# Moving the key and record loads of a graph kernel's gather stages to ScalarE's DMA queue, two rounds ahead

### Which function is being tuned?

```python
edge_index = stack([src, dst])
h = max(layernorm(x), 0)
x = x + attention_layers(h)        # 3 layers
h = max(layernorm(x), 0)
x = x + gin_layers(h, edge_attr)   # 3 layers
# attention layer: h = x @ W; e = leaky(s[src] + d[dst]); softmax of e over the edges of one dst;
#   x = x + sigmoid(sum over edges and self loop of alpha * h[src] + b)
# gin layer: agg = segment_sum(x[neighbour] joined with (or plus) edge features, other end) ;
#   h = relu(bn(agg @ w1 + b1)) @ w2 + b2
```

### Which lines change?

The loads of keys and records leave SP's program. ACT issues them, on its own DMA queue: the first two rounds ahead of the stage, and then, in round `i`, those of round `i+2` into the buffers that round `i` has just used, behind the copy of `hLS` (L1181) and a wait for the masks of round `i` (`h_m`). On DVE `gather_index(i + 1)` moves from the head of round `i` to behind the masks of round `i`. In the second passes of layers 1 and 2, SP's wait for the gathered records and their store move from the head of its round to the end. A new semaphore `s_rs` tells ACT that all records are stored.

```diff
+                def records_out(i, s, h, m=m):
                     if m and inside(i - 1):
                         sp.wait_ge(r_g[1 - s], 64 * ((m - 1) * RS[1 - s] + h + (s - 1) // 2 + 1))
                         sp.sem_inc(s_gate, 1)
                         sp.dma_start(rs_d[...], RG[:, 1 - s, :, :]...).then_inc(r_st[1 - s], 16)
...
                 def p2_round(i, rr, h, ...):
                     record_parts(i, s, h)
...
+                    records_out(i, s, h)
...
                 def h_round(i, s, n, m=m):          # SP
                         totals_out(m, i - 1, 1 - s)
-                    if not isinstance(i, int) or i < R - 1:
-                        key_load(m, i + 1, 1 - s)
-                        if m == 0:
-                            record_load(i + 1, 1 - s)
...
-                    record_load(0, 0)
-                key_load(m, 0, 0)
+                    sp.sem_inc(s_rs, 1)
...
+            act.wait_ge(s_dclr, 1)
+            act.wait_ge(s_rs, 1)
             for m in range(M):
+                if m:
+                    for k in range(2):
+                        act.wait_ge(e_st[k], 16 * (NA * m + 1))
+                        act.wait_ge(e_se[k], 16 * (NA + 1))
+                for k in range(2):
+                    if m == 0:
+                        record_load(k, k)
+                    key_load(k, k)
                 def h_round(i, s, n, m=m):          # ACT
                     act.wait_ge(h_lp, r + 1)
                     act.copy(hLS[:, s, 0:AW[m]], ...).then_inc(h_ls, 1)
+                    if not isinstance(i, int) or i < R - 2:
+                        act.wait_ge(h_m, r + 1)
+                        act.sem_inc(s_gate, 1)
+                        if m == 0:
+                            record_load(i + 2, s)
+                        key_load(i + 2, s)
...
                 def h_round(i, s, n, m=m, ...):     # DVE
-                    if not isinstance(i, int) or i < R - 1:
-                        gather_index(i + 1, 1 - s, n + s)
                     v.wait_ge(h_kb[s], 16 * (m * RS[s] + n + 1))
...
                     v.scalar_tensor_tensor(out=hIN[s][0:U + 1, :, :], ...).then_inc(h_m, 1)
+                    if not isinstance(i, int) or i < R - 1:
+                        gather_index(i + 1, 1 - s, n + s)
```

More of the change, by code:

```diff
@@ L175, in gnn_program @@
         s_prep, s_setup, s_pe, s_dclr = [sem(n) for n in ["s_prep", "s_setup", "s_pe", "s_dclr"]]
+        s_rs = sem("s_rs")
         s_v = sem("s_v")
@@ L634, in record_parts, with p2_round @@
                                      RG[:, 1 - s, :, :].rearrange("p u w -> p (u w)")).then_inc(r_st[1 - s], 16)
-                def p2_round(i, rr, h, m=m, record_parts=record_parts):
+                def p2_round(i, rr, h, m=m, record_parts=record_parts, records_out=records_out):
                     s, r = rr % 2, m * R + i
@@ L677, in _ @@
                 p_rounds(sp, p2_round)
[L680 to L690, removed]
             def g_load(i, b):
@@ L1174, in _, with key_load, record_load @@
                 p_rounds(act, p2_round)
-            for m in range(M):
+            def key_load(i, s):
+                act.dma_start(hKB[:, s, :, :].rearrange("p u e -> p (u e)"),
+                              skey_d[bass.ds(i * (U * P), U * P)].rearrange("(o n) -> o n", o=1)
+                              .to_broadcast([P, U * P])).then_inc(h_kb[s], 16)
+            def record_load(i, s):
+                act.dma_start(hRB[:, s, :, :].rearrange("p u w -> p (u w)"), rs_d[bass.ds(i * P, P), :]
+                              ).then_inc(h_rb[s], 16)
+            act.wait_ge(s_dclr, 1)
+            act.wait_ge(s_rs, 1)
+            for m in range(M):
+                if m:
[6 more added lines that the diff above has]
+                    key_load(k, k)
                 def h_round(i, s, n, m=m):
```

### What did one profiled run look like?

One profiled execution on the slowest core, in us unless ns is written; L12 is line 12 of the kernel. 1 busy time (PEld: TensorE's weight loads), 2 busy tenths in 40 slices (PEclk: granted clock), 3 DMA queues, 4 the chain that ended last, 5 costly groups with the idle time before them and its releaser, 6 DMA issues.

```text
span 11465.2 us, 167530 instructions
## 1 busy us (share of the span) xinstructions
PE 7428.5 (65%) x38956; PEld 5343.6 (47%) x38956; DVE 5067.7 (44%) x21687; ACT 4222.4 (37%) x8737; POOL 6391.0 (56%) x6557
## 2 busy tenths in 40 slices
PE   5666666780055510444443343799999899998999
PEld 3333333770055510444422222566666577665667
DVE  5666666894555531444422222444322223222444
ACT  5666665440022200333322222466511455211444
POOL 5666665677666677566632222672166672466760
PEclk8777777995577755677755555899966899766999
DMA  4555554665533355333333433786533787434997
GB/s 148 176 174 178 174 174 163 182 190 198 194 110 111 113 171 198 110 119 119 115 125 123 129 122 126 231 268 204 156 116 116 225 278 222 138 120 152 319 309 245
DMA packets 1525690, 1960.66 MB, mean 171 GB/s; under 512 B 240186, under 2 KB 977768, under 8 KB 1519146
## 3 DMA queue, kind: packets, MB, share of 16 engines
q1 hardware_dynamic: 1320244, 1567.25, 41.7%
q0 software_dynamic: 196784, 388.68, 11.7%
q10 hardware_dynamic: 8390, 2.21, 0.1%
HBM read 1046.92 MB, written 943.93 MB: 174 GB/s over the span
## 4 chain that ended last, share of the span: by engine, by line
PE 37%; issue 9%; DMA 9%; POOL 9%; DVE 3%; SPq 3%; ACT 3%; DVEq 0%; POOLq 0%; ACTq 0%
PE ps L1541 8%; PE ps L1528 8%; PE ps L1480 4%; PE ps L1500 3%; POOL bXs L942 3%; PE ps L1499 3%; POOL aT L1029 2%; DMA hRB<-rs_d 2%; PE ps L1529 2%; DMA eET<-eaT_d 2%; ACT aYG L1205 2%; PE ps L1446 2%; PE ps L1518 2%; PE ps L1447 1%; POOL y_d L967 1%
## 5 line engine op out<-in xcount | busy, mean ns | idle before, releaser
L1029 POOL DMA_INDIRECT aT<-x_d,hGI x784 | 818.3, 1044 | 1243.3 <-DMA x_d<-aH 766.7
L1059 POOL DMA_INDIRECT agg_d<-aYG,fOI x1176 | 1204.0, 1024 | 461.1 <-issue 321.3
L1528 PE MATMUL ps<-aS,W1X 128*128 128x512 f32 x2352 | 1220.2, 600 | 47.0 <-DMA eET<-eaT_d 45.9
L1480 PE MATMUL ps<-aT,hLM 128*9 128x128 f32 (+1 forms) x2352 | 536.5, 419 | 1011.1 <-DVE aH L2242 442.4
L1229 ACT ACTIVATE aT<-ps,BNT,BNS 128x512 f32<-128x512 f32 x1176 | 905.9, 774 | 657.7 <-PE ps L1529 638.2
L1541 PE MATMUL ps<-W,aT 128*128 128x128 f32 x9408 | 1108.4, 276 | 36.8 <-ACT aS L1223 36.8
L1541 PEld LDWEIGHTS ps<-W,aT 128*128 128x128 f32 x9408 | 1073.5, 192 | 60.9 <-ACT aS L1223 59.2
L1288 PE MATMUL ps<-aT,W 128*128 128x512 f32 x1176 | 834.3, 816 | 391.2 <-DVE aT L1707 391.1
L1029 POOL DMA_INDIRECT aT<-gc_d,hGI x392 | 423.2, 1080 | 1033.6 <-DVE hGI L2217 924.8
L942 POOL DMA_INDIRECT bXs<-x_d,bGI x784 | 792.3, 1011 | 250.8 <-issue 227.0
L1480 PEld LDWEIGHTS ps<-aT,hLM 128*9 128x9 f32 x2352 | 298.7, 132 | 1222.2 <-DVE aH L2242 422.6
(11 more groups left out here) (356 smaller groups left out, 18313.3 us busy)
## 6 DMA issues: line engine op xcount, KB each, us to landing
x_d<-aO SPq DMA_DIRECT2D x392, 256.0 KB
x_d<-aH SPq DMA_DIRECT2D x392, 256.0 KB
msg_d<-bXs SPq DMA_DIRECT2D x147, 512.0 KB, 2.7
bXs<-msg_d SPq DMA_DIRECT2D x147, 512.0 KB
bXd<-skey_d SPq DMA_DIRECT2D x147, 512.0 KB, 5.3
aX<-y_d SPq DMA_DIRECT2D x292, 256.0 KB, 3.3
agg_d<-zeros SPq DMA_DIRECT2D x197, 290.0 KB
agg_d<-zeros SPq DMA_DIRECT2D x197, 256.0 KB, 3.6
```

The lines of the kernel that those rows point to most:

```text
L1029: pool.indirect_dma_start(hX[:, s, u, 0:C], None, gin_in[m], bass.IndirectOffsetOnAxis(ap=hGI[:, s, u:u + 1], axis=0), bounds_check=n_last ...
L1059: pool.indirect_dma_start(agg_d[m], bass.IndirectOffsetOnAxis(ap=fOI[:, s, u:u + 1], axis=0), fS[:, s, u * AW[m]:(u + 1) * AW[m]], None, b ...
L1480: mm = pe.matmul(last, hLM[:, s, u, :], hX[:, s, u, 0:w], start=(u == 0), stop=(u == U - 1 and first_round))
L1528: pe.matmul(z, W1X[:, m, h * P:(h + 1) * P], eHT[:, k, :], start=True, stop=False)
```

### How fast was the old version?

| what | value |
|---|---|
| median of 3 runs | 11475.79 us (11463.98 to 11485.58) |
| profiled execution | 11466.84 us, span 11465.2 us |
| busy, share of the span | PE 65%, DVE 44%, ACT 37%, POOL 56% |
| mean granted TensorE clock | 0.758 of full speed |
| second pass of layer 1, of layer 2 | about 900 us, about 1050 us |
| gather stage of layer 0, 1, 2 | about 1444 us, 648 us, 630 us |

### What was expected?

Waits for records, not a busy engine, were taken to bound layer 0's gather stage and the second passes. Gains of 537 + 0 + 205 = 742 us off the median of 11476 gave 10735 us, range 10600 to 10940.

### Did it help?

Run time went down by 5.9%.

The changed kernel takes 10790.72 us, the median of 4 runs (10781.82 to 10800.47); the kernel before, run on the same chip, took 11472.25 (11463.98 to 11485.58). The ratio is 0.9405, with a 95% interval of 0.9389 to 0.9421: 681 us, or 5.9%, faster. The forecast was 10735, its range 10600 to 10940. The profiled execution took 10781.82 us, its span 10780.2; the span before was 11465.2, so the two profiles differ by 685.0 us.

A forecast was written before the change was run, and what follows sets the result against it.

The forecast's parts named there:

- Layer 0's gather stage: Once waits for keys and records go, a round falls from 30.67 to 19.0 us; 537 us gained, bounds 647 and 357.
- The turn's terms: Layer 0's gather stage, a round: 16.6 us from one `g_rows` to the next, plus 1.7 and 0.7, 19.0 in all.
- The 1.7 us for keys and records: Layer 0's gather stage: 592 KB of keys and records in the burst of stores add 1.7 us a round.
- 16.6 + 0.7 = 17.3: Layer 0's gather stage: 16.6 us for loads, stores, landing and `g_rows`, plus 0.7, about half of POOL's gather.
- The fast rival: Layer 0's gather stage: keys and records slip in before the burst, 16.6 us a round, 10612 us total; chance 0.18.
- The slow rival: Layer 0's gather stage: the burst carries everything, 22.9 us a round, 10914 us total; chance 0.19.
- The rival of issue time alone: Layer 0's path loses just SP's two issues, 1.6 us a round; with 205 makes 280, 11196 us total; chance 0.05.
- Layers 1 and 2: Gather stages of layers 1 and 2: the change costs and gains nothing; bounds -40 and +20 us together.
- The rival in which ACT is held up: Gather stages: ACT's DMA issues delay it, eating the 742 us gain from 7.5 us an issue on; chance 0.03.
- The second passes: Second passes of layers 1 and 2: SP's later records wait gives POOL slack; 205 us gained, bounds 217 and 0.
- POOL becomes the bound, and the gain is its waiting: Second passes: POOL sets the pace and its waits go, 96.8 us in layer 1 and 120.3 in layer 2.
- the 12 us that had been taken off the 217: Second passes: 205 us taken, not 217, since layer 2's loop from POOL over ACT and DVE may keep some waiting.

### Why was the prediction right, and where it missed?

**Layer 0's gather stage: right, in mechanism and size.** What goes from the path and what is late next came as forecast: the wait of the earlier trace rows is gone, and ACT waits 10.8 us a round for `gd_d<-aYG`, where 6 to 9 were expected. The 46 inner turns took 19.36 us each (the last but one copy less the second, over 46) against a forecast of 19.0; the stage gave 523 us against 537. The turn's terms hold one by one where a run took one apart. The 1.7 us for keys and records is 1.84 by the run that moved them. What is then left is 17.50 in the inner turns (17.35 over all 48), against 16.6 + 0.7 = 17.3. That the rest above 16.6 is POOL's gather was not tried by itself, so the closeness of this term may be luck.

**The fast rival fell** because the asks did not slip in ahead of the burst. It would have come closer with the ask at another place: 17.50 us where it said 16.6. The slow rival's 22.9 us was not reached either: 19.36 lies 3.5 below it.

**The rival of issue time alone** would have been 11196 us. The run with SP's early ask bears on its rule. The Trainium skill ("DMA: Bandwidth & Descriptors", section "Issuing engines are not separate DMA queues") says that DMAs from several engines share the same DMA engines, so that issuing from more of them saves only the sequencer's time. The runs agree with it twice: the asks cost the turn 1.84 us from ACT's queue too, and SP's queue does as well as ACT's when the place is right (ratio 0.9322 for both). The gain of 11 us a round is no issue time; it is that the ask no longer stands behind a wait in a program's order.

**Layers 1 and 2: right.** Nothing was forecast, between -40 and +20 us, and 5 us more were measured. These 5 us are within what the stages vary by themselves: the two took 647.7 and 629.9 us before, 638.0 and 644.6 after, and 644.5 and 646.0 in the run that moved only the records and left the gather stages as they were. ACT's asks take 0.34 us in the median and 0.65 at most in the three stages, and the index copy's place is worth nothing measurable. The rival in which ACT is held up needed 7.5 us an issue.

**The second passes: the place was right, the term mis-sized.** The step was "POOL becomes the bound, and the gain is its waiting". POOL did become the bound and all its waiting went, the full 217 us. But I took the length of POOL's own issues as fixed, 1.02 us in the earlier trace rows, and it was not. 205 was forecast, 172 measured; and the 12 us that had been taken off the 217 were for waiting that might stay in layer 2's other loop, of which none stayed, so that they made the miss smaller by luck. Layer 2's account closes with the rows above: 120.3 us of waits gone, 49.9 us of longer scatters, 17.0 of shorter record gathers, 2.8 of shorter index copies (12.9 to 10.1, L983 and L970), which makes 90.2 against 88.7 measured. Layer 1 lost in the same way: of the 96.8 us of waits that went, 83.0 were gained, its scatters taking 400.6 us in place of 386.5 and its record gathers 197.0 in place of 200.0. Once POOL no longer stood still, DVE's additions of two SBUF tiles fell on its scatter issues. Counted over layer 2's pass from both engines' timelines, they overlapped scatters for 12.0 of 124.8 us before, and record gathers or an idle POOL for most of the rest; after the change it was 105.2 of 124.9 us. The 100 scatters with such an overlap then took 1.48 us each, the 291 without 1.00. The sign that this would be so stood in the trace before, where the record gathers had a mean of 1109 ns and a longest scatter took 1557, and I passed over it. The Trainium skill has the rule ("SBUF — State Buffer", section "Who interferes with whom"): a VectorE instruction with two SBUF inputs contends with a GpSimd instruction that reads SBUF, and issue order decides which of the two blocks. The profile lists the index tile `bOI` among what the scatter reads. The trace agrees in direction: 1.48 and 1.66 us in place of 0.97, and 29.6 us less without one of the additions. In size, 93.2 us more of overlap went with 49.9 us more of issue time, about half.

**The sum.** 742 us were forecast (taken from 11476 this is 10734, not 10735) and the profiles give 685: 14 are missing from layer 0's gather stage, 35 from what was won ahead of it (170 for 205), and 8 were given back elsewhere, 5 of these in the gather stages of layers 1 and 2.

**What stays open.** The loop that now sets 15.2 us a round with the stores first was read from its waits, and no run took it apart. What POOL's gather takes from the burst (0.7 us a round in the forecast), and the 3 us given back outside the stages told of, are below what these runs separate.

### What carries over to other kernels?

When you take a wait off the path, work out the turn of what is late next, and look for it where it already shows: the rounds at the end of a stage, where one wait has gone, gave 16.6 us for this turn, and 17.50 were measured once keys and records were out of it. Count a prefetch's distance in time between the ask and the use, not in rounds of its index, and don't send it just ahead of a burst that sets the pace; which engine asks matters less. And where an engine becomes the bound, ask whether its instructions' own durations will hold once it stops standing still: what overlapped with its idle time will overlap with its work.

### What did the runs show of the hardware that was not expected?

GpSimd's indirect DMA issues are not of fixed length: 0.97 us, and 1.48 and 1.66 beside additions of two SBUF tiles on VectorE. In layer 2's second pass, where nothing else holds POOL any more, the mean scatter issue rose from 0.99 to 1.12 us, 50 us for 392 of them; 29.6 of these went when one of the two additions was left out.

Transfers asked for just ahead of a burst of stores slow the issues on another queue too: in the turns shown, with keys and records in the burst, SP needed 4.01 us for four stores and not 3.32, and the last store landed 6.67 us after its issue began and not 5.54.
